# Integer softmax: both integer quotients made by ScalarE, with the rounding constant added in a pass of its own

### What does this kernel compute?

```python
def _int_softmax(x_int, sf, output_bit=8, n=15):
    x_int = x_int - jnp.max(x_int, axis=-1, keepdims=True)
    x_int = x_int + _floor_ste(x_int / 2.0) - _floor_ste(x_int / 16.0)
    x0 = jax.lax.stop_gradient(jnp.floor(-1.0 / sf))
    x_int = jnp.maximum(x_int, n * x0)
    q = _floor_ste(x_int / x0)
    r = x_int - x0 * q
    exp_int = jnp.clip(_floor_ste((r / 2.0 - x0) * jnp.exp2(n - q)), 0.0, None)
    esum = jnp.minimum(jnp.sum(exp_int, axis=-1, keepdims=True), 2.0 ** 31 - 1.0)
    factor = _floor_ste((2.0 ** 31 - 1.0) / esum)
    exp_int = _floor_ste(exp_int * factor / 2.0 ** (31 - output_bit + 1))
    return (exp_int, 1.0 / 2.0 ** (output_bit - 1))
...
attn_int = jnp.einsum('bhnd,bhmd->bhnm', q, k)
sm_int, s_sm = _int_softmax(attn_int, s_attn)
ctx_int = jnp.einsum('bhnm,bhmd->bhnd', sm_int, v)
```

### What was edited?

ScalarE computes 1.5 d - 0.25 (XA) and d/16 - 15/32 (XB) from the scores, with offsets that GpSimd makes from the row maxima, and a third pass adds the rounding constant to XB. VectorE adds the constant to XA and subtracts XB in one instruction. The removal of the 2^23 constant, the clip at zero and the row sum become a ScalarE Relu with an accumulator. The order of the work on each engine is changed, too: the scores, maxima and quotients are made one group ahead.

```diff
 scalar engine
-            def differences(g):
-                act.wait_ge(s["max_done"], g + 1)
...
-                    nc.scalar.activation(DI[:, g % 2, r, :], S[g % 2][:, r, :], ACT.Identity,
-                                         bias=neg_max[:, g % 2, r:r + 1]).then_inc(s["diff_done"], 1)
+            def parts(g):
+                act.wait_ge(s["offsets_done"], 2 * (g + 1))
+                if g >= 2:
+                    act.wait_ge(s["x_done"], g - 1)
                 for r in range(ROWS):
+                    nc.scalar.activation(XA[:, g % 2, r, :], S[g % 2][:, r, :], ACT.Identity, scale=1.5,
+                                         bias=offset_a[:, g % 2, r:r + 1]).then_inc(s["parts_done"], 1)
+                    nc.scalar.activation(XB[:, g % 2, r, :], S[g % 2][:, r, :], ACT.Identity, scale=1.0 / 16,
+                                         bias=offset_b[:, g % 2, r:r + 1]).then_inc(s["parts_done"], 1)
+                if g == 0:
+                    act.wait_ge(s["constants_made"], 3)
+                act.wait_ge(s["parts_done"], 2 * ROWS * (g + 1))
+                nc.scalar.activation(XB[:, g % 2, :, :], XB[:, g % 2, :, :], ACT.Identity, bias=rounding[:, 0:1]
+                                     ).then_inc(s["rounded"], 1)
+
+            def exponentials(g):
+                act.wait_ge(s["whole_done"], g + 1)
+                if g >= 2:
+                    act.wait_ge(s["factor_done"], g - 1)
+                for r in range(ROWS):
+                    nc.scalar.activation(X[:, g % 2, r, :], X[:, g % 2, r, :], ACT.Relu, bias=less_whole[:, 0:1],
+                                         accum_out=total[:, g % 2, r:r + 1]).then_inc(s["exp_done"], 1)
...
+            parts(0)
             for g in range(n + 2):
-                if g < n:
-                    differences(g)
+                if 1 <= g <= n:
+                    exponentials(g - 1)
+                if g + 1 < n:
+                    parts(g + 1)
                 if g >= 2:
                     copy_out(2 * (g - 2))
...
 gpsimd
-                nc.gpsimd.tensor_tensor(XN[:, g % 2, :, :], DI[:, g % 2, :, :], HALVED[:, :, :], ALU.add
...
-                nc.gpsimd.tensor_tensor(XN[:, g % 2, :, :], XN[:, g % 2, :, :], SIXTEENTH[:, :, :], ALU.subtract
...
+                pool.wait_ge(s["max_done"], g + 1)
...
+                nc.gpsimd.tensor_scalar(offset_a[:, g % 2, :], neg_max[:, g % 2, :], 1.5, -0.25, ALU.mult, ALU.add
+                                        ).then_inc(s["offsets_done"], 1)
+                nc.gpsimd.tensor_scalar(offset_b[:, g % 2, :], neg_max[:, g % 2, :], 1.0 / 16, -15.0 / 32, ALU.mult,
+                                        ALU.add).then_inc(s["offsets_done"], 1)
 vector engine
-            def shifts(g):
...
-                ts(HALVED[:, :, :], DI[:, g % 2, :, :], 1, None, ALU.arith_shift_right).then_inc(s["shifted"], 1)
-                ts(SIXTEENTH[:, :, :], DI[:, g % 2, :, :], 4, None, ALU.arith_shift_right
...
             def quotient(g, x):
+                dve.wait_ge(s["rounded"], g + 1)
...
+                stt(out=x, in0=XA[:, g % 2, :, :], scalar=ROUND, in1=XB[:, g % 2, :, :], op0=ALU.add,
+                    op1=ALU.subtract).then_inc(s["x_done"], 1)
                 dve.wait_ge(s["x_done"], g + 1)
-                ts(x, XN[:, g % 2, :, :], x0_15[:, 0:1], None, ALU.max).then_inc(s["clipped"], 1)
+                then(ts(x, x, x0_15[:, 0:1], None, ALU.max))
...
-            def exponentials(g, x):
+            def powers(g, x):
...
-                then(ts(x, x, -0.25, WHOLE, ALU.add, ALU.add))
-                then(ts(x, x, WHOLE, 0.0, ALU.subtract, ALU.max))
-                then(nc.vector.tensor_reduce(total[:, :], x, AX.X, ALU.add))
...
+                ts(x, x, -0.25, WHOLE, ALU.add, ALU.add).then_inc(s["whole_done"], 1)
+
+            def factors(g):
+                dve.wait_ge(s["exp_done"], ROWS * (g + 1))
...
-            for g in range(n + 2):
-                x = X[:, (g - 1) % 2, :, :]
+            maxima(0)
+            for g in range(n + 1):
+                if g + 1 < n:
+                    maxima(g + 1)
                 if g < n:
-                    maxima(g)
-                if g >= 2:
-                    probabilities(g - 2)
-                if 1 <= g <= n:
-                    quotient(g - 1, x)
+                    quotient(g, X[:, g % 2, :, :])
+                if g >= 1:
+                    factors(g - 1)
                 if g < n:
-                    shifts(g)
-                if 1 <= g <= n:
-                    exponentials(g - 1, x)
+                    powers(g, X[:, g % 2, :, :])
+                if g >= 1:
+                    probabilities(g - 1)
```

More of the change, by code:

```diff
@@ L2581, in integer_softmax_attention @@
         O = [psum(nc, ctx, f"O{i}", [P, HALF]) for i in range(2)]
[L2582 to L2585, removed]
+        XA = sbuf(nc, ctx, "XA", [P, 2, ROWS, SEQ])
+        XB = sbuf(nc, ctx, "XB", [P, 2, ROWS, SEQ])
         X = sbuf(nc, ctx, "X", [P, 2, ROWS, SEQ])
@@ L2590, in integer_softmax_attention @@
         neg_max = sbuf(nc, ctx, "neg_max", [P, 2, ROWS])
-        total = sbuf(nc, ctx, "total", [P, ROWS])
+        offset_a = sbuf(nc, ctx, "offset_a", [P, 2, ROWS])
+        offset_b = sbuf(nc, ctx, "offset_b", [P, 2, ROWS])
+        total = sbuf(nc, ctx, "total", [P, 2, ROWS])
         factor = sbuf(nc, ctx, "factor", [P, 2, ROWS])
         round_up = sbuf(nc, ctx, "round_up", [P, 1])
+        less_whole = sbuf(nc, ctx, "less_whole", [P, 1])
+        rounding = sbuf(nc, ctx, "rounding", [P, 1])
         s = ctx.enter_context(stage_semaphores(
-            nc, "bias_made scores_in max_done diff_done shifted x_half x_done clipped step factor_done scaled "
-            "probs_done turned copied out_in out_read"))
+            nc, "constants_made scores_in max_done offsets_done parts_done rounded x_done step whole_done exp_done factor_done "
+            "scaled probs_done turned copied out_in out_read"))
         block = ctx.enter_context(nc.Block())
@@ L2602, in scores @@
                 if g >= 2:
-                    pe.wait_ge(s["diff_done"], ROWS * (g - 1))
+                    pe.wait_ge(s["parts_done"], 2 * ROWS * (g - 1))
                 for r in range(ROWS):
@@ L2633, in values @@
                 ins.then_inc(s["out_in"], 1)
+            scores(0)
             for g in range(n + 3):
-                if g < n:
-                    scores(g)
+                if g + 1 < n:
+                    scores(g + 1)
                 for i in (2 * (g - 2), 2 * (g - 2) + 1):
@@ L2645, in _ @@
         def _(act):
-            def differences(g):
-                act.wait_ge(s["max_done"], g + 1)
+            def parts(g):
+                act.wait_ge(s["offsets_done"], 2 * (g + 1))
                 if g >= 2:
-                    act.wait_ge(s["shifted"], 2 * (g - 1))
-                    act.wait_ge(s["x_half"], g - 1)
+                    act.wait_ge(s["x_done"], g - 1)
                 for r in range(ROWS):
-                    nc.scalar.activation(DI[:, g % 2, r, :], S[g % 2][:, r, :], ACT.Identity,
-                                         bias=neg_max[:, g % 2, r:r + 1]).then_inc(s["diff_done"], 1)
+                    nc.scalar.activation(XA[:, g % 2, r, :], S[g % 2][:, r, :], ACT.Identity, scale=1.5,
[14 more added lines that the diff above has]
+                                         accum_out=total[:, g % 2, r:r + 1]).then_inc(s["exp_done"], 1)
             def scale(g):
-                act.wait_ge(s["bias_made"], 1)
                 act.wait_ge(s["factor_done"], g + 1)
@@ L2689, in _ @@
         def _(pool):
-            pool.memset(round_up[:, :], -0.5 + 2.0 ** -18).then_inc(s["bias_made"], 1)
+            pool.memset(round_up[:, :], -0.5 + 2.0 ** -18).then_inc(s["constants_made"], 1)
+            pool.memset(less_whole[:, :], -WHOLE).then_inc(s["constants_made"], 1)
+            pool.memset(rounding[:, :], ROUND).then_inc(s["constants_made"], 1)
             for g in range(n):
-                pool.wait_ge(s["shifted"], 2 * (g + 1))
+                pool.wait_ge(s["max_done"], g + 1)
                 if g >= 2:
-                    pool.wait_ge(s["clipped"], g - 1)
-                nc.gpsimd.tensor_tensor(XN[:, g % 2, :, :], DI[:, g % 2, :, :], HALVED[:, :, :], ALU.add
-                                        ).then_inc(s["x_half"], 1)
-                pool.wait_ge(s["x_half"], g + 1)
-                nc.gpsimd.tensor_tensor(XN[:, g % 2, :, :], XN[:, g % 2, :, :], SIXTEENTH[:, :, :], ALU.subtract
-                                        ).then_inc(s["x_done"], 1)
+                    pool.wait_ge(s["parts_done"], 2 * ROWS * (g - 1))
+                nc.gpsimd.tensor_scalar(offset_a[:, g % 2, :], neg_max[:, g % 2, :], 1.5, -0.25, ALU.mult, ALU.add
+                                        ).then_inc(s["offsets_done"], 1)
+                nc.gpsimd.tensor_scalar(offset_b[:, g % 2, :], neg_max[:, g % 2, :], 1.0 / 16, -15.0 / 32, ALU.mult,
```

(36 more changed lines are left out.)

### What does the profiler show before the change?

The page is one execution under the profiler, slowest core; times in us unless marked ns, Lnnn a source line. Parts: engine busy times, 40 slices in busy tenths (PEclk is TensorE's granted clock), DMA queues, the critical chain, the costliest instruction groups (busy, mean ns, idle before and its releaser), DMA issues. The chain is left out here.

```text
span 5288.7 us, 39649 instructions
## 1 busy us (share of the span) xinstructions
PE 4110.3 (78%) x12103; PEld 2003.5 (38%) x12103; DVE 3769.7 (71%) x2899; ACT 2547.1 (48%) x4461; POOL 2680.8 (51%) x1264
## 2 busy tenths in 40 slices
PE   2598988989888989898989879696986111499795
PEld 1133333333333333333333334392545000279452
DVE  0299999999999999999999964403313899622263
ACT  0466676767676767666766653332011222212242
POOL 4178788888888888888787850111000233111000
PEclk9899999999999999999999988897575555599896
DMA  1223232323232232223232310070010000139100
GB/s 43 88 78 142 73 135 80 133 77 115 105 108 102 101 119 94 116 85 135 82 128 85 135 48 1 22 230 26 0 54 10 0 0 0 27 100 254 33 1 9
DMA packets 94975, 419.46 MB, mean 79 GB/s; under 512 B 18811, under 2 KB 39732, under 8 KB 58508
## 3 DMA queue, kind: packets, MB, share of 16 engines
q1 hardware_dynamic: 86292, 402.00, 22.2%
q0 software_dynamic: 5792, 8.30, 0.5%
q10 hardware_dynamic: 2680, 6.62, 0.5%
HBM read 400.87 MB, written 16.01 MB: 79 GB/s over the span
## 5 line engine op out<-in xcount | busy, mean ns | idle before, releaser
L832 POOL TENSOR_TENSOR H<-H,CR 128x2048 f32<-128x2048 f32 x352 | 1591.6, 4529 | 352.7 <-DVE H L892 352.4
L892 DVE TENSOR_TENSOR_SCAN H<-DA,DB 128x2048 f32<-128x2048 f32 x384 | 1696.8, 4419 | 83.0 <-PE Y L715 74.9
L715 PE MATMUL Y<-H,ident 128*128 128x512 f32 x3072 | 1457.0, 626 | 99.8 <-POOL H L832 99.8
L767 ACT ACTIVATE DA<-DT,A 128x512 f32<-128x512 f32 x1536 | 974.6, 710 | 148.4 <-DVE H L892 147.2
L715 PEld LDWEIGHTS Y<-H,ident 128*128 128x128 f32 x3072 | 609.3, 202 | 945.4 <-issue 785.6
L879 DVE TENSOR_TENSOR DB<-DTUP,BR 128x2048 f32<-128x2048 f32 x384 | 882.2, 2297 | 83.6 <-ACT DTUP L775 62.3
L419 PE MATMUL R<-FO,WIN 96*128 96x512 f32 x792 | 371.4, 605 | 37.8 <-ACT G L467 32.8
L436 PE MATMUL R<-U,DG 128*128 128x508 f32 (+3 forms) x792 | 356.6, 593 | 7.9 <-ACT U L427 7.9
L2618 PE MATMUL T<-ident_b,PR 128*128 128x128 bf16 x192 | 29.0, 307 | 355.4 <-DVE PR L2751 355.4
L419 PEld LDWEIGHTS R<-FO,WIN 96*128 96x128 f32 x792 | 149.6, 192 | 244.0 <-issue 176.9
L436 PEld LDWEIGHTS R<-U,DG 128*128 128x128 f32 x792 | 148.2, 190 | 205.9 <-issue 174.7
(11 more groups left out here) (495 smaller groups left out, 6271.5 us busy)
## 6 DMA issues: line engine op xcount, KB each, us to landing
BR<-bc_rows SPq DMA_DIRECT2D x130, 1024.0 KB, 6.9
CR<-bc_rows SPq DMA_DIRECT2D x130, 1024.0 KB, 6.4
WU<-s_up SPq DMA_DIRECT2D x25, 1152.0 KB, 8.4
WD<-s_down SPq DMA_DIRECT2D x25, 576.0 KB, 5.0
WD<-a_w SPq DMA_DIRECT2D x23, 579.0 KB, 3.9
WU<-a_w SPq DMA_DIRECT2D x23, 576.0 KB, 5.0
DG<-m_diag SPq DMA_DIRECT2D x17, 768.0 KB, 4.4
WIN<-m_in SPq DMA_DIRECT2D x17, 576.8 KB, 4.7
```

The costliest lines, as they stand in the source:

```text
L715: ins = nc.tensor.matmul(Y[:, :], c["ident"][:, :], H[:, v % RING, r, :], start=(n == 0), stop=(n == STATE - 1))
L767: nc.scalar.activation(DA[:, v % RING, r, :], DT[:, m, half[j % 2]], ACT.Exp, scale=A[:, t % 2, at:at + 1]).then_inc(s["da_ready"], 1)
L832: nc.gpsimd.tensor_tensor(H[:, v % RING, :, :], H[:, v % RING, :, :], CR[:, q, :, :], ALU.mult).then_inc(s["hc_done"], 1)
L892: nc.vector.tensor_tensor_scan(H[:, v % RING, :, :].rearrange("p r t -> p (r t)"), DA[:, v % RING, :, :].rearrange("p r t -> p (r t)"), DB ...
```

### How long did it take before?

| what | us |
|---|---|
| time, median of 3 runs (5283.96 to 5310.97) | 5287.28 |
| the profiled execution's own time; its span | 5290.4; 5288.7 |
| softmax stage, stretch 4133 to 4565 us of the span | 432.00 |
| in it, busy: VectorE; GpSimd; ScalarE; TensorE | 382.38; 154.45; 116.26; 66.38 |
| VectorE in a group: row maxima L2710; row sum L2737 | 1.22; 1.22 |
| VectorE in a group: two shifts, L2717 and L2718; clip L2736 | 0.69; 0.69; 0.69 |
| VectorE's wait for the scaling, ahead of L2751 | 0.94 |
| ScalarE in a group: two copies of turned probabilities, L2667, each | 0.59 |
| ScalarE: read-out L2673, once in two groups | 0.37 |
| ScalarE, another stage: Exp of 256 columns L1167; its accumulator read | 0.470; 0.196 |

### Did it help?

The kernel now needs 2.7% less time.

The changed kernel takes 5140.06 us, as the median of 4 runs (5131.77 to 5174.37), against 5285.62 us for the kernel before; the ratio is 0.9731, with a 95% interval from 0.9674 to 0.9787. It is faster by about 146 us.

What follows compares the result with a forecast made beforehand. VectorE paces the softmax, with ScalarE nearly level: a group falls from 17.36 to 10.4 us, 10.8 with handshakes. 24 x 6.56 = 157 us less, minus about 5 for fill and drain, leaves 152: 5135 us, range 5108 to 5172.

Steps and rivals of the forecast that it cites:

- the fill and drain of the pipeline: Pipeline start and end, with two ScalarE passes ahead of the first quotient: claimed to take back about 5 us.
- GpSimd's two large passes: GpSimd's add and subtract of shifted tiles in each group; removing them gives VectorE back about 1.96 + 2.03 us.
- the last multiply: VectorE pass slowed while GpSimd works: 3.24 us, against 1.28 us in the last group.
- the pass after it: VectorE pass following the last multiply: 2.72 us beside GpSimd's work, 0.69 us in the last group.
- VectorE's own work: VectorE per group: loses two shifts and one clip (3 x 0.69) and row sum (1.22), gains a 1.28 us pass.
- the old wait of 0.94 us: VectorE's one steady wait per group, for ScalarE's scaling pass; the new order would probably remove it.
- ScalarE's work: ScalarE per group: quotients, rounding, scaling, Relu, copies and half a read-out, 10.0 us, about 10.3 with drains.
- the 0.3 us for drains between dependent passes: Some drains between ScalarE's dependent passes, claimed to bring its group from 10.0 to about 10.3 us.
- the handshakes: Waits between ScalarE and VectorE: 0.4 us a group allowed, for 10.8 us expected.
- The rival that failed: Handshakes put ScalarE's 10.3 and VectorE's 10.4 us in series: 20.7 us a group, 5367 us; chance of slower 0.03.

### Why was the prediction right?

The forecast was 5135 us, and the kernel took 5140.06 us. The direction and the main mechanism held; one wait was left out of the sum, and the fill and drain of the pipeline were priced too high.

**The main cause: GpSimd's two large passes no longer hold up VectorE.** The forecast took 3.99 us a group for this: the last multiply falling from 3.24 to 1.28 us and the pass after it from 2.72 to 0.69 us. It was right. With nothing changed in the kernel before but GpSimd's two passes cut from 1,024 to 4 columns (the rest of their tile set to zero once ahead of the groups), a group fell from 17.36 to 13.39 us, and the stage by 95.3 us: 64% of the 148.8 us that the whole change brought there. With two such passes put back into the changed kernel, on tiles that nothing else reads, a group rose from 11.13 to 14.22 us and the stage by 73.4 us, and two quite different VectorE passes took 2.72 us each instead of 0.69.

The Trainium skill, "SBUF — State Buffer", section "Who interferes with whom", says that VectorE and GpSimd share one pair of ports, which one of them holds at a time, and that "Issue order, not op shape, decides who blocks." The traces agree: in the changed kernel a GpSimd offset instruction that began 0.17 us after a VectorE pass ended 0.06 us after it (4303.51 against 4303.45 us), and where GpSimd's large passes were put back, a VectorE pass that began after one of them took 2.72 instead of 0.69 us.

**VectorE's own work.** The forecast took away two shifts, a clip and a row sum, and added a pass over two tiles. From the 13.39 us left without GpSimd's hindrance, the shifts (0.61 and 0.60 from start to start), the clip (0.73) and the sum (1.25) go and the new pass (1.25) comes: 11.5 us, with the old wait of 0.94 us still in it, and 11.13 was measured, with one of 0.88. With clip and sum alone put back on VectorE, a group took 12.15 us and the stage 25.8 us more. So moving these 1.97 us was worth 1.02 us a group, because VectorE now waits 0.88 us for ScalarE. No run tests the shifts, the new pass or the new order of the work by itself, so how the rest of the gain divides among them is not shown.

**ScalarE's work.** The forecast had 10.3 us a group. Measured are 11.13 us less a wait of 1.90, or 9.2 us: the four Relu passes with their accumulators start 0.49 us apart, and take about 2.0 instead of 2.4 us; two copies and half a read-out take 1.07 instead of 1.36 us; and the 0.3 us for drains between dependent passes did not appear. This error of 1.1 us and the missing wait of 1.90 us partly cancel, and that is luck.

**The step that failed: the handshakes.** The forecast let VectorE's old wait for the scaling, 0.94 us, go with the new order, put 0.4 us for handshakes on top of 10.4 us, for 10.8 us a group, and gave no price to GpSimd's new offsets. VectorE's own 10.26 us were right to 0.2 us, but its wait for the scaling stayed, at 0.88 us a group. GpSimd's offsets, two instructions on 128 x 4, take 0.20 us each in the first groups, and 1.10 and 0.71 us in the running stage, where each begins just after a VectorE pass over SBUF tiles and ends just after it. ScalarE waits 1.90 us for them, inside the chain from the probabilities to the next probabilities. With these offsets made by ScalarE (0.5 us from the first to the quotients) a group took 10.17 us, VectorE's wait was gone, the stage fell from 276.4 to 256.3 us and the kernel took 5114.16 us. Against the forecast 10.8 us, the measured 11.13 cost 24 x 0.33 = 8 us of the gain.

**Fill and drain.** The forecast let them take back 5 us. The stage before is 24 x 17.36 + 8.7 us, the stage after 24 x 11.13 + 9.3 us, so they took back about 0.6 us. Against the forecast 157 - 5 = 152 us the stage gained 149.5 - 0.6, about 149 us: the pace gave 8 us less than forecast, and fill and drain took 4 us less, so the two errors half cancel. That the total came within about 5 us is partly luck, too, as the four runs of the changed kernel spread over 43 us.

**The rival that failed.** ScalarE and VectorE in series would have made 20.7 us a group. They worked side by side: ScalarE's 9.2 and VectorE's 10.3 us fit into 11.13, with ScalarE making the quotients of the next group while VectorE works on this one. No run keeps the old order with the new work, so that the order was needed for this is argued and not shown.

### What carries over to other kernels?

When one VectorE instruction has two durations in a trace, look at what GpSimd was doing in the long ones; the short one, here found in the last group, is the price without it. Work taken from GpSimd can then be worth more on VectorE than work taken from VectorE itself: here GpSimd's two passes were worth 95.3 us of the stage, the clip and the row sum 25.8 us. The reverse holds, too: a tiny GpSimd instruction between two engines took here as long as the VectorE pass over SBUF tiles that it began behind, so it must be priced from the place where it will stand. Made by ScalarE instead, the same short step no longer set the pace.

### What did the runs show that was not expected?

GpSimd's 128 x 4 instruction took 0.20 us beside VectorE's reduction of PSUM scores and 1.10 us behind its two-tile pass over SBUF; in the kernel before, cut to 4 columns, it took 1.17 and 1.24 us. In the profile this waiting is shown as busy time of GpSimd, and likewise on VectorE: the longer durations of 3.24 and 2.72 us count as busy. When GpSimd's two passes were cut to 4 columns in the kernel before, VectorE's busy time in the stage fell from 378.73 to 287.06 us with the same 432 instructions, so about 92 us of it (23 groups of 3.99 us) had been waiting. ScalarE's accumulator read is recorded with 0.19 us, but the Relu passes that have one start only 0.49 us apart, about the 0.50 us at which the scaling passes without one run (2.08 us for four).
